# LayerNorm statistics of two graphs in one VectorE instruction

### What is the reference?

```python
x = _layernorm(x + _L0_gnn_ref(x, adj, ...), axis=-1)            # 8 heads, leaky-ReLU attention
x = _layernorm(x + _L1_gnn_ref(x, adj, ...), axis=-1)            # 1 head, then ELU
x = _layernorm(x + _L2_gnn_ref(x, nodemask, adj, ...), axis=-1)  # gated relations, then ReLU
x = _layernorm(x + _L3_gnn_ref(x, adj, ...), axis=-1)            # 4 heads, softmax, output projection
```

### Which lines change?

One `bn_stats` now reads two graphs, with their elements interleaved by the access pattern (the view `p g d -> p d g`), so that its even elements are one graph and its odd elements the other. Mean and count times variance of each graph are then read where `bn_stats` left them, `bn_aggr` and the wait ahead of it are dropped, and the factor 1/128 goes into the scale of ScalarE's Ln and into GpSimd's first step. The queues of GpSimd, ScalarE, VectorE and TensorE hold the same calls in another order. ScalarE's three table loads by hand are moved too: the first from the head of the queue to behind the first five `copy_rows` and `copy_sums` calls, the second from layer 0's last LayerNorm to the first tanh, the third behind the first tile's exponentials of layer 3.

```diff
@@ class Rows
-        self.stats = sb(f"stats{L}", [N, G, 6], F32)
-        self.moments = sb(f"moments{L}", [N, G, 2], F32)
+        self.stats = sb(f"stats{L}", [N, G // 2, 6], F32)
+        moments = self.stats[:, :, :].rearrange("p a (g m) -> p (a g) m", m=3)
+        self.mean, self.squares = moments[:, :, 1], moments[:, :, 2]
...
     def statistics(self, dve, n, a=0, b=2):
 
-        nc = self.nc
         dve.wait_ge(self.written, self.each * n + self.each * b // 2)
-        for g in range(a * NG // 2, b * NG // 2):
-            ins = nc.vector.bn_stats(self.stats[:, at(n, g), :], self.rows[:, at(n, g), :])
-        ins.then_inc(self.counted, b - a)
-        dve.wait_ge(self.counted, 2 * n + b)
-        for g in range(a * NG // 2, b * NG // 2):
-            ins = nc.vector.bn_aggr(self.moments[:, at(n, g), :], self.stats[:, at(n, g), :])
+        for p in range(2 * n + a, 2 * n + b):
+            ins = self.nc.vector.bn_stats(self.stats[:, p, :], self.rows[:, 2 * p:2 * p + 2, :].rearrange("p g d -> p d g"))
         ins.then_inc(self.joined, b - a)
...
-        nc.scalar.activation(self.log[:, c], self.moments[:, c, 1], ACT.Ln, bias=self.k["eps"][:, :]).then_inc(self.logged, b - a)
+        nc.scalar.activation(self.log[:, c], self.squares[:, c], ACT.Ln, bias=self.k["eps"][:, :], scale=1.0 / D).then_inc(self.logged, b - a)
...
-        nc.gpsimd.tensor_scalar(self.log[:, tile(n)], self.moments[:, tile(n), 1], EPS, None, ALU.add).then_inc(self.logged, 2)
+        nc.gpsimd.tensor_scalar(self.log[:, tile(n)], self.squares[:, tile(n)], 1.0 / D, EPS, ALU.mult, ALU.add).then_inc(self.logged, 2)
...
-            nc.vector.scalar_tensor_tensor(self.offset[:, tile(n)], self.moments[:, tile(n), 0], -1.0, self.rstd[:, tile(n)],
+            nc.vector.scalar_tensor_tensor(self.offset[:, tile(n)], self.mean[:, tile(n)], -1.0, self.rstd[:, tile(n)],
                                            ALU.mult, ALU.mult).then_inc(self.moved, 1)
...
-            ins = nc.vector.tensor_scalar(self.rows[:, c, :], self.rows[:, c, :], self.moments[:, c, 0:1], self.rstd[:, c:c + 1],
+            ins = nc.vector.tensor_scalar(self.rows[:, c, :], self.rows[:, c, :], self.mean[:, c:c + 1], self.rstd[:, c:c + 1],
                                           ALU.subtract, ALU.mult)
@@ ScalarE's queue, the calls around the table loads (its other calls, and the other three queues, are reordered too)
-            nc.scalar.preload_act_table_set("natural_log_exp_and_others"); l0.copy_hidden(act, 0, 0); l0.copy_hidden(act, 0, 1)
+            l0.copy_hidden(act, 0, 0); l0.copy_hidden(act, 0, 1); l0.copy_shift(act, 0); l0.factors(act, 0)
...
+            l0.copy_rows(act, 1, 0); l0.copy_sums(act, 0, 0); l0.copy_rows(act, 1, 1)
+            nc.scalar.preload_act_table_set("natural_log_exp_and_others"); l0.copy_shift(act, 3); l0.copy_sums(act, 0, 1)
...
-            l1.row_exp(act, 1); l1.copy_xt(act, 2); r0.root_act(act, 3); nc.scalar.preload_act_table_set("exp_and_others")
-            r0.normalize_act(act, 3); l1.column_exp(act, 2); l1.row_exp(act, 2); l1.copy_xt(act, 3); l1.divide_rest(act, 1)
...
+            l1.row_exp(act, 3); nc.scalar.preload_act_table_set("exp_and_others"); l2.tanh(act, 0); r1.normalize_act(act, 1)
...
-            l2.tanh(act, 3); nc.scalar.preload_act_table_set("natural_log_exp_and_others"); l3.exps(act, 0, 0); l3.copy_xt(act, 1)
...
+            l3.exps(act, 0, 2); l3.copy_q(act, 1); l3.copy_v(act, 0); l3.copy_k(act, 1); l3.exps(act, 0, 3)
+            nc.scalar.preload_act_table_set("natural_log_exp_and_others"); l3.copy_xt(act, 2); l3.exps(act, 1, 0)
```

More of the change, by code:

```diff
@@ L76, in __init__ @@
         self.each = 2 if L == 3 else 1
-        self.stats = sb(f"stats{L}", [N, G, 6], F32)
-        self.moments = sb(f"moments{L}", [N, G, 2], F32)
+        self.stats = sb(f"stats{L}", [N, G // 2, 6], F32)
+        moments = self.stats[:, :, :].rearrange("p a (g m) -> p (a g) m", m=3)
+        self.mean, self.squares = moments[:, :, 1], moments[:, :, 2]
         self.log, self.rstd, self.offset = (sb(f"{n}{L}", [N, G], F32) for n in ("log", "rstd", "offset"))
-        self.counted, self.joined, self.logged, self.rooted, self.moved, self.ln, self.ln_act = (
-            sem(f"rows{L}_{n}") for n in "counted joined logged rooted moved ln ln_act".split())
+        self.joined, self.logged, self.rooted, self.moved, self.ln, self.ln_act = (
+            sem(f"rows{L}_{n}") for n in "joined logged rooted moved ln ln_act".split())
     def statistics(self, dve, n, a=0, b=2):
-        nc = self.nc
         dve.wait_ge(self.written, self.each * n + self.each * b // 2)
-        for g in range(a * NG // 2, b * NG // 2):
-            ins = nc.vector.bn_stats(self.stats[:, at(n, g), :], self.rows[:, at(n, g), :])
-        ins.then_inc(self.counted, b - a)
-        dve.wait_ge(self.counted, 2 * n + b)
-        for g in range(a * NG // 2, b * NG // 2):
-            ins = nc.vector.bn_aggr(self.moments[:, at(n, g), :], self.stats[:, at(n, g), :])
+        for p in range(2 * n + a, 2 * n + b):
+            ins = self.nc.vector.bn_stats(self.stats[:, p, :], self.rows[:, 2 * p:2 * p + 2, :].rearrange("p g d -> p d g"))
         ins.then_inc(self.joined, b - a)
@@ L1198, in _ @@
         def _(pool):
[L1199 to L1203, removed]
@@ L1204, in _ @@
-            l0.residual(pool, nc.gpsimd, 1); l0.divide(pool, nc.gpsimd, 2); l0.residual(pool, nc.gpsimd, 2)
+            const.set_idle(pool); l0.set_parts(pool, 0); l0.values(pool, nc.gpsimd, 0); l0.set_parts(pool, 1)
+            l0.high(pool, nc.gpsimd, 1); l0.low(pool, nc.gpsimd, 1); l0.values(pool, nc.gpsimd, 1); l0.set_parts(pool, 2)
+            data.load_adj(pool); l0.high(pool, nc.gpsimd, 2); l0.low(pool, nc.gpsimd, 2); l0.divide(pool, nc.gpsimd, 0)
+            l0.residual(pool, nc.gpsimd, 0); l0.set_parts(pool, 3); l0.values(pool, nc.gpsimd, 2); l0.high(pool, nc.gpsimd, 3)
@@ L1205, in _ @@
+            l0.low(pool, nc.gpsimd, 3); l0.divide(pool, nc.gpsimd, 1); l0.residual(pool, nc.gpsimd, 1)
+            l0.values(pool, nc.gpsimd, 3); l0.divide(pool, nc.gpsimd, 2); l0.residual(pool, nc.gpsimd, 2)
             l0.residual(pool, nc.gpsimd, 3); l1.residual(pool, 0); r1.root_pool(pool, 0); l1.residual(pool, 1); l1.residual(pool, 2)
-            r1.root_pool(pool, 1); r1.root_pool(pool, 2); l1.residual(pool, 3); r2.root_pool(pool, 0); r1.root_pool(pool, 3)
+            r1.root_pool(pool, 1); r1.root_pool(pool, 2); r2.root_pool(pool, 0); l1.residual(pool, 3); r1.root_pool(pool, 3)
@@ L1207, in _ @@
             data.load_adjtb(pool); l3.biased(pool, 0); r2.root_pool(pool, 1); l3.biased(pool, 1); r2.root_pool(pool, 2)
-            l3.mask(pool, nc.gpsimd, 0, 0); l3.mask(pool, nc.gpsimd, 0, 1); l3.biased(pool, 2); l3.mask(pool, nc.gpsimd, 1, 0)
-            l3.mask(pool, nc.gpsimd, 1, 1); r2.root_pool(pool, 3); l3.biased(pool, 3); l3.mask(pool, nc.gpsimd, 2, 0)
-            l3.mask(pool, nc.gpsimd, 2, 1); l3.mask(pool, nc.gpsimd, 3, 0); l3.mask(pool, nc.gpsimd, 3, 1)
+            l3.mask(pool, nc.gpsimd, 0, 0); l3.mask(pool, nc.gpsimd, 0, 1); r2.root_pool(pool, 3); l3.mask(pool, nc.gpsimd, 1, 0)
@@ L1212, in _ @@
+            l3.mask(pool, nc.gpsimd, 1, 1); l3.mask(pool, nc.gpsimd, 2, 0); l3.mask(pool, nc.gpsimd, 2, 1)
+            l3.mask(pool, nc.gpsimd, 3, 0); l3.mask(pool, nc.gpsimd, 3, 1); l3.biased(pool, 2); l3.biased(pool, 3)
         @block.scalar
         def _(act):
-            nc.scalar.preload_act_table_set("natural_log_exp_and_others"); l0.copy_hidden(act, 0, 0); l0.copy_hidden(act, 0, 1)
-            l0.copy_hidden(act, 1, 0); l0.copy_shift(act, 0); l0.factors(act, 0); l0.copy_hidden(act, 1, 1); l0.bases(act, 0)
@@ L1216, in _ @@
[L1216 to L1224, removed]
@@ L1239, in _ @@
[L1239 to L1243, removed]
@@ L1244, in _ @@
-            r3.root_act(act, 3, 0, 1); r3.root_act(act, 3, 1, 2)
+            l0.copy_hidden(act, 0, 0); l0.copy_hidden(act, 0, 1); l0.copy_shift(act, 0); l0.factors(act, 0)
+            l0.copy_hidden(act, 1, 0); l0.copy_hidden(act, 1, 1); l0.copy_hidden(act, 2, 0); l0.copy_rows(act, 0, 0)
+            l0.bases(act, 0); l0.copy_shift(act, 1); l0.factors(act, 1); l0.bases(act, 1); l0.copy_hidden(act, 2, 1)
+            l0.copy_rows(act, 0, 1); l0.copy_hidden(act, 3, 0); l0.copy_shift(act, 2); l0.factors(act, 2); l0.copy_hidden(act, 3, 1)
@@ new lines, in _ @@
+            l0.copy_rows(act, 1, 0); l0.copy_sums(act, 0, 0); l0.copy_rows(act, 1, 1)
+            nc.scalar.preload_act_table_set("natural_log_exp_and_others"); l0.copy_shift(act, 3); l0.copy_sums(act, 0, 1)
+            l0.copy_turned(act, 0, 0); l0.copy_turned(act, 0, 1); l0.copy_rows(act, 2, 0); l0.copy_sums(act, 1, 0); l0.bases(act, 2)
+            l0.copy_rows(act, 2, 1); l0.copy_sums(act, 1, 1); l0.factors(act, 3); const.bounds(act); l0.copy_turned(act, 1, 0)
+            l0.bases(act, 3); l2.check(act, 0); r0.root_act(act, 0); l0.copy_rows(act, 3, 0); l0.copy_turned(act, 1, 1)
@@ new lines, in _ @@
```

(114 more changed lines are left out.)

17 lines of the change are left out of this document (removed).

### What did one profiled run look like?

The page is one execution under the profiler, slowest core; times in us unless marked ns, Lnnn a source line. Parts: engine busy times, 40 slices in busy tenths (PEclk is TensorE's granted clock), DMA queues, the critical chain, the costliest instruction groups (busy, mean ns, idle before and its releaser), DMA issues.

```text
span 119.6 us, 2955 instructions; the slowest of 8 cores (118.1 to 119.6 us)
## 1 busy us (share of the span) xinstructions
PE 99.2 (83%) x1002; PEld 69.5 (58%) x1002; DVE 89.2 (75%) x325; ACT 86.2 (72%) x203; POOL 52.0 (43%) x79
## 2 busy tenths in 40 slices
PE   6989889999899998479577686999999999979300
PEld 2567656675576666356456465587777477655300
DVE  1315899889999998897698969678708079795980
ACT  4046776649897879999947844699987889986630
POOL 5003698076483343332664585468393325700000
PEclk9999999999999999999999999999999999999995
DMA  3997988100000000000000002900000000020043
GB/s 84 206 257 249 299 293 279 74 8 0 3 5 0 0 0 5 3 0 0 3 0 0 0 0 9 160 12 3 0 5 0 5 0 3 0 92 1 0 175 99
DMA packets 3571, 6.98 MB, mean 58 GB/s; under 512 B 353, under 2 KB 1249, under 8 KB 3426
## 3 DMA queue, kind: packets, MB, share of 16 engines
q1 hardware_dynamic: 2882, 5.19, 14.1%
q0 software_dynamic: 672, 1.57, 6.0%
HBM read 6.24 MB, written 1.05 MB: 61 GB/s over the span
## 4 chain that ended last, share of the span: by engine, by line
PE 54%; DVE 22%; ACT 13%; issue 6%; POOL 1%; DVEq 0%; ACTq 0%; POOLq 0%
PE banks L974 6%; PE banks L581 5%; DVE stats L88 5%; PE banks L546 4%; PE banks L207 4%; PE banks L922 3%; PE banks L832 3%; PE banks L934 3%; PE banks L417 3%; PE banks L596 2%; PE banks L945 2%; PE banks L528 2%; DVE pp L993 2%; PE banks L1005 2%; DVE moments L92 2%
## 5 line engine op out<-in xcount | busy, mean ns | idle before, releaser
L557 DVE SCALAR_TENSOR_TENSOR pp<-banks,floor,adjt 128x1024 f32<-128x1024 f32 x16 | 19.7, 1265 | 1.0 <-PE banks L546 0.9
L128 ACT ACTIVATE rows<-rows,offset,rstd 128x128 f32<-128x128 f32 x24 | 10.5, 486 | 3.6 <-DVE offset L115 3.6
L993 POOL TENSOR_TENSOR pp<-pp,adjtb 128x512 f32<-128x512 f32 x8 | 9.1, 1164 | 5.7 <-ACT pp L985 5.6
L88 DVE BATCH_NORM_STATS2 stats<-rows 128x6 f32<-128x128 f32 x48 | 10.4, 280 | 0.4 <-POOL rows L636 0.3
L985 ACT ACTIVATE pp<-banks,nobound 128x512 f32<-128x512 f32 x16 | 10.1, 689 | 0.6 <-PE banks L974 0.6
L832 PE MATMUL banks<-w2b,xt 128*128 128x256 f32 x32 | 7.8, 387 | 2.4 <-ACT xt L818 2.3
L581 PE MATMUL banks<-pp,yv 128*17 128x128 f32 x256 | 9.1, 275 | 0.4 <-POOL yv L565 0.3
L107 POOL TENSOR_TENSOR rstd<-log,minushalf 128x4 f32<-128x4 f32 x8 | 8.3, 1036 | 1.2
L1042 DVE TENSOR_TENSOR on<-banks,rec 128x512 f32<-128x512 f32 (+1 forms) x5 | 2.8, 576 | 8.0 <-PE banks L1032 4.1
L565 POOL TENSOR_TENSOR yv<-wh,yv 128x512 f32<-128x512 f32 x4 | 4.4, 1112 | 9.7 <-ACT yv L474 9.6
L832 PEld LDWEIGHTS banks<-w2b,xt 128*128 128x128 f32 x32 | 5.8, 190 | 4.1 <-issue 2.4
(11 more groups left out here) (197 smaller groups left out, 272.2 us busy)
## 6 DMA issues: line engine op xcount, KB each, us to landing
xt<-in_xt SPq DMA_DIRECT2D x4, 256.0 KB, 5.7
adjt<-in_adjt SPq DMA_DIRECT2D x4, 256.0 KB, 8.7
x<-in_x SPq DMA_DIRECT2D x4, 256.0 KB, 9.2
adj<-in_adj POOLq DMA_DIRECT2D x1, 1024.0 KB, 7.3
out_ngd<-xb SPq DMA_DIRECT2D x3, 256.0 KB, 2.5
rest<-in_rest SPq DMA_DIRECT2D x1, 513.0 KB
adjtb<-in_adjt POOLq DMA_DIRECT2D x1, 512.0 KB, 7.5
last<-in_last SPq DMA_DIRECT2D x1, 256.5 KB
```

The lines of the kernel that those rows point to most:

```text
L88: ins = nc.vector.bn_stats(self.stats[:, at(n, g), :], self.rows[:, at(n, g), :])
L128: ins = self.nc.scalar.activation(self.rows[:, a, :], self.rows[:, a, :], ACT.Identity, bias=self.offset[:, a:a + 1], scale=self.rstd[:, a ...
L557: self.nc.vector.scalar_tensor_tensor(self.pp[:, g], self.S[g % 2][:, :].rearrange("p (h n) -> p h n", n=N), self.floor[:, n:n + 1], self. ...
L993: ops.tensor_tensor(self.pp[n % 2][:, h], self.pp[n % 2][:, h], self.data.adjtb[:, tile(n), :].rearrange("p g n -> p (g n)"), ALU.mult).th ...
```

### How fast was the old version?

| | |
|---|---|
| time, median of 3 runs (lowest to highest) | 123.02 us (122.97 to 123.59) |
| profiled execution: its own time, span of its slowest core | 123.25 us, 119.6 us |
| TensorE matmul busy | 99.2 us (83%) |
| VectorE busy | 89.2 us (75%) |
| ScalarE busy | 86.2 us (72%) |
| GpSimd busy | 52.0 us (43%) |
| chain that ended last, by engine | TensorE 54%, VectorE 22%, ScalarE 13%, issue 6% |
| chain that ended last, lines of the change | statistics (L88) 5%, aggregation (L92) 2% |

### Faster or slower?

New time over old: 0.963, so faster.

The changed kernel takes 118.45 us (median of 4 runs, 117.98 to 118.84) against 123.00 us before: 4.55 us less, a ratio of 0.963 (95% interval 0.957 to 0.969). The profiled execution took 118.21 us, with a span of 114.9 us on its slowest core.

A forecast was written before the change was run, and what follows sets the result against it. The binding engine was said to change: TensorE full from 75 to 101 us, held up by ScalarE and VectorE from 43.3 to 60. Of 3.4 us at most, 2 us were taken: 121.0 us, 8 in 10 between 118.6 and 123.4.

The forecast's parts named there:

- The cost of a paired statistic: On VectorE, one statistic over two graphs (256 elements) was estimated at 0.41 us, two at 0.74 us.
- The rival that gave a slower kernel: Alternate reads, 512 B apart, halve VectorE's rate: 0.55 us per paired statistic, 124.0 us with new waits; slower had 0.15.
- VectorE's saving: Statistics and aggregations per LayerNorm tile get 0.54 us shorter, 8.6 us over 16 tile passes of VectorE's 89.2.
- The share of it on the path: Of some 8 us of statistics and aggregations on the chain, about 42% would go, 3.4 us at most.
- a little over half: Part of the 3.4 us expected to show, 2 us, since full TensorE or ScalarE swallows gain and reordering brings waits.
- The new order: Reordered engine queues were given no gain of their own, only new waits, without a separate size.
- The table load: ScalarE's second load, 1.28 us on the chain, moves before the first tanh, where ScalarE may be waiting anyway.
- the first load: ScalarE's first table load moves from the idle start into the queue, counted against the gain without a size.

### Why was the prediction right in direction and wrong in size?

The forecast was 121.0 us, between 118.6 and 123.4; measured were 118.45 us, 4.55 us less than before where 2 were forecast.

**The main cause.** The paired statistics take VectorE time away from a queue that other engines wait for. With them alone, in the old order, the kernel took 119.74 us, 3.0 us less than the kernel before beside it; VectorE's busy time fell from 89.2 to 81.4 us. With VectorE work that nobody uses put behind them, its busy time went back to 88.5 us and the kernel took 123.62 us, beside 123.16 before: the gain was gone but for some 0.5 us in the span of the median core, although the signal to the reciprocal root stood ahead of that work. The other 1.5 us come from the new order of the queues, which pays only with the short statistics: the new order with the old statistics took 124.32 us, 1.6 us more than the kernel before.

**The cost of a paired statistic: right.** The prediction worked out 0.41 us for one and 0.74 for two from two copies of 128 and 256 elements. Measured were 0.42 and 0.76. The rival that gave a slower kernel, that reading two graphs alternately would halve the rate (0.55 us each), did not occur.

**VectorE's saving: right for the instruction.** 8.6 us were forecast; the instruction alone saved 7.8. In the changed kernel the total is 4.6 us lower, since in the new order some normalizing instructions run beside GpSimd's and are stretched: their line takes 10.5 us, and 7.1 with the paired statistics in the old order.

**The share of it on the path: the step that failed.** The prediction took 42% of the 8 us that statistics and aggregations had on the chain, 3.4 us at most, and then "a little over half", because where TensorE or ScalarE is full the gain would be swallowed. The instruction alone gave 3.0 of the 3.4 us. For TensorE the discount was taken twice: none of these 8 us lay between layer 3's first and last scores, where TensorE is full. That stretch did not move (22.60 us before and after), as forecast, but the chain had not counted a gain there in the first place. Some 3.5 of the 8 us lay behind the last scores; 42% of that is 1.5 us, and with the instruction alone the part behind the last scores became 1.45 us shorter, so nothing was swallowed. The other 4.6 us lay ahead of layer 3's scores; 42% of that is 1.9 us, and the part from layer 1's first `expand` to layer 3's first scores became 1.4 us shorter, so a quarter was.

**The new order: the second step that failed.** The prediction gave it no gain, only "waits of its own". It brought 1.5 us, so that even the 3.4 us "at most" were passed. With the new order up to layer 3's first scores and the old one behind, the kernel took 119.85 us, the time of the old order throughout; but measured between the same matmuls on every core, which a late start of one core does not touch, the layers ahead gave 0.5 us (38.00 against 38.50 with the old order throughout), and the end of layer 3 0.4 in the changed kernel (9.40 against 9.80). At that end, with the paired statistics in the old order the last denominators came 4.96 us after the last scores, held by VectorE's masks, sums and statistics; in the new one 4.18 us, with TensorE running through.

**The table load: open in part.** The prediction counted on the second load, 1.28 us on the chain, leaving the path. Put back in the changed kernel, it made the time 119.30 us, 0.85 us more, with overlapping intervals. Between the first `expand` and layer 3's first scores it cost 0.2 us on six of eight cores, and 1.5 on two whose granted clock fell to 0.57; so the load itself took 0.2 us of the path and not 1.28. Of the first load the prediction said that it would move "from the idle start into the queue": a load did run in the queue, at 19.38 us, but one still ran at the idle start, at 0.73 us, so that there was one more.

**The range.** Both misses go the same way. The instruction's 3.0 us alone would have stayed in the range; with the order's 1.5 us on top, the time fell 0.15 us below the lower end.

### What carries over to other kernels?

Where a queue feeds the engine that ends the run, start from the chain's share of a removed step (here 3.0 of 3.4 us came): a discount for a full engine belongs only to the parts of it that lie in its stretch. To tell an engine's time from the latency of one step, put the same amount of idle work back behind that step's signal and look whether the gain stays. A new order is worth judging only with the durations it was made for, as the same order can lose time with the old ones. When two kernels differ by less than the spread of their slowest cores, cut each core's trace at the same instructions: here stretches that agree to 0.1 us between cores told apart what the times did not.
